# A scratch tensor of split V weights in HBM, stored by quarters so that each quarter is loaded in whole rows

### What is the reference?

```python
def attn(x, W):                     # x: 2048 x 1024 for one batch element
    kv = x @ W.T
    K, V = kv[..., :d], kv[..., d:]
    scores = einsum('bqd,bkd->bqk', x, K) + causal_mask
    return x + einsum('bqk,bkd->bqd', softmax(scores), V)

x = layernorm(x + attn(x, W))
x = layernorm(x + ffn(x, W_r, W_k, W_v, mu_r, mu_k))   # gated, three 1024 x 1024 matmuls
```

### What does the change do?

`wvp` becomes 512 x 4096 instead of 2048 x 1024, with the same number of elements. Row `q*128 + p` now holds, side by side, all 16 pieces (eight blocks, high and low) of 256 columns that partition `p` needs in quarter `q`. So the load of half a quarter takes 128 rows of 4 KB where it took 8 pieces of 512 B for each partition. A store of FSH or FSL, one DMA of 128 rows of 2 KB before, becomes four DMAs of 128 rows of 512 B each, all through `gdma`.

```diff
-    wvp_d = nc.dram_tensor("wvp", [2 * D, D], BF16, kind="Internal").ap()
+    wvp_d = nc.dram_tensor("wvp", [512, 4096], BF16, kind="Internal").ap()
...
-    wvp4 = wvp_d.rearrange("(c hl p) d -> p c hl d", hl=2, p=128)
-    wvp3 = wvp_d.rearrange("(chl p) d -> p chl d", p=128)
+    wvpP = wvp_d.rearrange("(q p) (chl x) -> q p chl x", p=128, x=256)
...
-        gdma(wvp4[:, j, 0, :], FSH3)
-        M[("spl_out", j)] = gdma(wvp4[:, j, 1, :], FSL3)
+        for qq in range(4):
+            gdma(wvpP[qq, :, j * 2, :], FSH3[:, qq * 256:(qq + 1) * 256])
+        for qq in range(4):
+            m_o = gdma(wvpP[qq, :, j * 2 + 1, :], FSL3[:, qq * 256:(qq + 1) * 256])
+        M[("spl_out", j)] = m_o
...
         M[("vw", q)] = dmago("dmk", WQ16[:, 0:8, :],
-                             wvp3[:, 0:8, q * 256:(q + 1) * 256])
+                             wvp_d[q * 128:(q + 1) * 128, 0:2048])
         M[("vwb", q)] = dmago("dmx", WQ16[:, 8:16, :],
-                              wvp3[:, 8:16, q * 256:(q + 1) * 256])
+                              wvp_d[q * 128:(q + 1) * 128, 2048:4096])
```

### Where does the old version spend its time?

One profiled execution on the slowest core, in us unless ns is written; L12 is line 12 of the kernel. 1 busy time (PEld: TensorE's weight loads), 2 busy tenths in 40 slices (PEclk: granted clock), 3 DMA queues, 4 the chain that ended last, 5 costly groups with the idle time before them and its releaser, 6 DMA issues.

```text
span 1795.0 us, 17816 instructions; the slowest of 8 cores (1789.7 to 1795.0 us)
## 1 busy us (share of the span) xinstructions
PE 1449.3 (81%) x7000; PEld 707.4 (39%) x7000; DVE 780.4 (43%) x1164; ACT 256.6 (14%) x303; POOL 32.9 (2%) x36
## 2 busy tenths in 40 slices
PE   0999898888788999988886530997997999889894
PEld 0444387775333444444442110443343334324340
DVE  4233232223544334333334479224653583467343
ACT  3010000000000000000001100321322223223310
POOL 0122000000000000000000000000000000000000
PEclk9999999998899999999998855998998999999997
DMA  6322200000000000000000000322152214224311
GB/s 206 94 71 76 53 3 23 25 24 1 0 1 1 0 1 1 1 1 1 1 1 1 0 0 24 106 86 79 49 151 70 88 54 151 71 59 123 103 57 47
DMA packets 41874, 85.36 MB, mean 48 GB/s; under 512 B 2624, under 2 KB 19136, under 8 KB 41792
## 3 DMA queue, kind: packets, MB, share of 16 engines
q1 hardware_dynamic: 35200, 67.45, 13.0%
q0 software_dynamic: 2432, 8.39, 1.6%
q10 hardware_dynamic: 4160, 8.39, 1.4%
HBM read 71.64 MB, written 12.58 MB: 47 GB/s over the span
## 4 chain that ended last, share of the span: by engine, by line
PE 75%; DVE 15%; ACT 4%; DMA 3%; issue 2%; DVEq 0%; SPq 0%; ACTq 0%
PE psAB L742 27%; PE psAB L350 12%; PE psV L432 11%; PE psAB L311 10%; PE psAB L267 9%; PE psT L555 2%; DMA X0F<-x 2%; DMA WQ<-wvp 1%; ACT PS L383 1%; DVE TB L790 1%; DVE T L820 1%; ACT T L783 1%; DVE X1F L620 1%; DVE T L613 1%; DVE T L814 1%
## 5 line engine op out<-in xcount | busy, mean ns | idle before, releaser
L742 PE MATMUL psAB<-TB,WFQB 128*128 128x512 bf16 x2304 | 523.3, 391 | 113.1 <-DVE WFQB L719 75.6
L742 PEld LDWEIGHTS psAB<-TB,WFQB 128*128 128x128 bf16 x2304 | 229.7, 100 | 409.9 <-issue 156.0
L311 PE MATMUL psAB<-WQ,X0H 128*128 128x256 bf16 x1024 | 176.3, 280 | 28.6 <-DMA WQ<-wvp 28.6
L719 DVE SCALAR_TENSOR_TENSOR WFQB<-WFQB,WFQE 128x1024 bf16<-128x1024 bf16 x96 | 117.0, 1223 | 186.1 <-ACT WFQB L715 184.7
L432 PE MATMUL psV<-VH,PT 128*128 128x512 bf16 x544 | 174.7, 419 | 27.4 <-DVE PT L417 27.4
L267 PE MATMUL psAB<-X0H,WQ 128*128 128x512 bf16 x512 | 153.9, 382 | 45.9 <-DVE WQ L245 45.9
L311 PE MATMUL psAB<-WQ,X0L 128*128 128x256 bf16 x512 | 143.5, 280 | 0.0
L715 ACT CAST WFQB<-WFQE 128x1024 bf16<-128x1024 f32 x96 | 99.9, 1040 | 283.7 <-PE psAB L742 225.6
L383 ACT ACTIVATE PS<-psAB,NEGM 128x512 f32<-128x512 f32 x40 | 27.1, 685 | 698.2 <-DVE NEGM L374 698.2
L350 PE MATMUL psAB<-KH,X0H 128*128 128x512 bf16 x320 | 121.5, 380 | 0.0
L350 PE MATMUL psAB<-KL,X0H 128*128 128x512 bf16 x320 | 121.5, 380 | 0.0
(11 more groups left out here) (139 smaller groups left out, 1165.2 us busy)
## 6 DMA issues: line engine op xcount, KB each, us to landing
WFQE<-wtr SPq DMA_DIRECT2D x32, 512.0 KB, 3.6
WFQE<-wtk SPq DMA_DIRECT2D x32, 512.0 KB, 3.7
WFQE<-wtv SPq DMA_DIRECT2D x32, 512.0 KB, 3.7
X0F<-x SPq DMA_DIRECT2D x4, 2048.0 KB, 12.4
y<-X1F ACTq DMA_DIRECT2D x4, 2048.0 KB, 9.5
WQE<-wat SPq DMA_DIRECT2D x8, 512.0 KB, 5.3
FSW<-wat POOLq DMA_DIRECT2D x8, 512.0 KB, 5.0
WQ<-wvp SPq DMA_DIRECT2D x8, 512.0 KB, 5.5
```

Source lines behind the costliest of these rows:

```text
L311: t.matmul(psAB.ap()[:, bank * 512: bank * 512 + 256], xw[:, cc, 1 + tc * 128: 1 + (tc + 1) * 128], WQ16[:, cc * 2 + wr, :], start=first, ...
L719: "vector", lambda v, s=s, h=h: v.scalar_tensor_tensor(WFQB4[:, :, s, 128:256], WFQB4[:, :, s, 0:128], -1.0, WFQE3[h][:, :, :], op0=ALU.mu ...
L742: t.matmul(psAB.ap()[:, bank * 512:(bank + 1) * 512], WFQB4[:, cc, s, wrow * 128:(wrow + 1) * 128], TB3[rhs_tb][:, cc, xofs: xofs + 512], ...
```

### How fast was the old version?

| | before |
|---|---|
| time, median of 3 | 1797.09 us (1796.81 to 1799.02) |
| profiled execution: its own time | 1796.72 us |
| profiled execution: span of the slowest core | 1795.0 us |
| PE busy | 1449.3 us (81%) |
| VectorE busy | 780.4 us (43%) |
| ScalarE busy | 256.6 us (14%) |
| GpSimd busy | 32.9 us (2%) |
| share of the chain that ended last: PE | 75% |
| of it DMA WQ<-wvp | 1% |

### Did it help?

Slower: a run takes 3.4% more time than it did.

The changed kernel takes 1861.83 us (median) and its own profiled execution has a span of 1860.2 us on the slowest core. Against the kernel before, the ratio is 1.0344 with a 95% interval of 1.0333 to 1.0355: slower by about 62 us (the kernel before has a median of 1799.65 us over all of its runs). (Every program here has some executions in which the cores of one die run at a lower clock; the ratios leave them out.)

The account below looks back on a forecast made before the run. The prediction took PE to bound the first 214 us, with GpSimd's serial store chain becoming the limit after the change. 1797 + 90 (later V load) - 6 (faster loads) gave about 1881 us, range 1854 to 1906.

Parts of the forecast that it names:

- the chain was hidden before and would become the limit: GpSimd's V-weight split: a block some 15 us under PE's 21, then 32 us, last store near 305 us, about +90 us.
- a quarter of the bytes saves little of a store: GpSimd's stores to `wvp`: 0.54 us issue plus about 2.3 us landing each, so eight cost 8 x 2.85 = 23 us.
- the rest of a block costs about 9 us: GpSimd's read, copy and subtract beside the stores: 9 us added to 23 us, making a block 32 us.
- The lower case of the prediction: GpSimd's chain with stores at 2.54 us and 8.2 us beside them: ends near 278 us, kernel about 1855 us.
- The upper case: GpSimd's chain with stores at 3.2 us, as in the slower pairs: ends near 330 us, kernel about 1907 us.
- K stalls too, but inside the same wait: ScalarE's V-weight copies stand ahead of later K weight splits, so K stalls, hidden in the wait; no size given.
- the four loads of the V quarters give back some 6 us: V loads with 4 KB rows: if 7.72 us become about 6, four loads give back some 6 us.
- The strongest other side: GpSimd's small stores land well under 1 us, eight fit PE's 21 us: about 1790 us; faster given 0.03.

### Why was the prediction right, and which terms were too large?

The main cause of the 62 us: GpSimd's stores of the split V weights wait for one another's landing, the change made eight of two in each block, and the chain of eight blocks grew from under to over the time that PE needs for K. A block went to 29.5 us in the mean against PE's 21.0, so the first V load started at 284.5 us instead of 214.7, and PE stood idle for 56.8 us before the V stage instead of 8.6. With the same eight stores issued without waits between them the kernel took 1795.16 us, ratio 0.9979 to the kernel before; with the stores alone cut into four, in the old layout, it took 1858.8 us.

*That the chain was hidden before and would become the limit* was right. In the kernel before the first V load waited for PE alone; in the changed one it waited 51.1 us for the last store after the K matmuls had ended. With four stores a block, at 19.7 us still under PE's 21.0, the kernel took 1794.63 us and lost nothing.

*That a quarter of the bytes saves little of a store* was right in kind and was the larger of the two terms that were mis-sized. A store was put at 2.85 us, 0.54 of issue and 2.3 of landing, the landing of a 256 KB store; eight were called 23 us. Most of the 64 KB stores took about 2.44 us, 0.54 and 1.90, but some took up to 5.3, and the mean was 2.64 us. Over 64 stores that is 168.8 us where 184 were forecast: 15 us too much. Had every store taken 2.44 us, the term would have been 28 us too large; the late landings, which the forecast did not foresee, took part of that back by luck.

*That the rest of a block costs about 9 us* was too high as well: read, copy and subtract took 8.1 us in the mean, 57.0 us in seven turns where 63 were forecast, although the kernel before had already shown 8.16 us. The two terms, 15 and 6 us, are the whole 21 us between the forecast end of the chain, 305 us, and the measured one, 283.9 us, and so nearly all of the difference between the forecast 1881 us and the measured 1861.83 us.

The lower case of the prediction, with stores of 2.54 us from a 64 KB load in the profile and 8.2 us beside them, gave 278 us and 1855 us and was nearer: a transfer of the same size and row length was the better row to go by, although it went the other way and from another queue. The upper case was worked out wrongly. Its store of 3.2 us was called that of the slower pairs, but it is half of 6.38 us, the faster of the two pairs that had been read (the other, 7.59 us, gives 3.8); and with 3.2 us a store the chain ends between 320 us (8.2 us beside the stores) and 326 us (9 us), so at 1902 us at most, not at 330 and 1907. The range's upper end, 1906 us, is that case's.

The Trainium skill, "DMA: Bandwidth & Descriptors", section "Anatomy of one DMA — SWDGE (gpsimd) path", states a fit of about 2.0 us plus the bytes over 436e3 for one such DMA. It puts most of the 2.0 us down to the receipt of the write. By the fit a 64 KB store costs an estimated 2.15 us and a 256 KB one 2.60 us. The trace agrees on the difference, 0.42 us measured (2.44 against 2.86 us, issue and landing of a typical store of each size) and 0.45 by the fit; both measured times lie some 0.3 us above it.

*That K stalls too, but inside the same wait*, was right: ScalarE took the copies of the V weights ahead of later K weight splits, K's last matmul moved from 213.7 to 232.4 us, and the V load waited 51.1 us more for the stores after K had ended.

*That the four loads of the V quarters give back some 6 us* fits the slowest cores, 25.21 to 18.89 us in sum, but by luck. It took the 7.72 us of one load, to become about 6, for all four (which makes 7 us, not 6), and that was the slowest such load on any core; over all cores the four loads went from 22.1 to 19.2 us in the mean, and two kernels with the new layout in which the stores are hidden were faster by 0.21% and 0.24% (ratios 0.9979 and 0.9976), about 4 us, with loads of 19.5 and 20.2 us. The gain is real, and less than what one slow core suggested; that the loads make up all of the 4 us was not shown.

The strongest other side, small stores that land in well under 1 us, did not occur: where each store waited for the one before, none landed in under 1.78 us from the end of its issue.

### What carries over to other kernels?

Where each DMA waits for the landing of the one before, count the DMAs and not the bytes: multiply the count by issue plus landing of the nearest size in the trace, and compare the chain with the engine that hides it. Here four stores a block kept the chain under PE's time and cost nothing; eight took it over and cost 62 us. Take the landings that came late into the sum: the mean store took 2.64 us where the typical one took 2.44. To rearrange data on the way to a scratch tensor, put many pieces into one DMA (two DMAs with 1024 pieces took 6.7 us) or issue the DMAs together and wait once (eight took 6.2 us); both kernels ran at 1794 to 1795 us, some 4 us under the kernel before. GpSimd's busy share of 3% did not say that it was off the path: its time went into waiting for landings.

### What did the runs show of the hardware?

- Size hardly mattered for these stores on GpSimd's queue: typically 1.90 us from the end of the issue for 64 KB and 2.32 us for 256 KB, with the latest at 4.8 and 4.1 us. Issue grew with the pieces in one DMA: 0.54 us for 128 of them, 0.72 for 256, 0.75 to 0.79 for 512.
- 512 B pieces cost these loads less than their number suggests: eight times fewer pieces, in rows of 4 KB, took the four loads of 1 MB from 22.1 to 19.2 us in sum, in the mean of the cores.
- In the old layout, with the stored rows 2 KB apart, many 64 KB stores landed in 1.78 to 1.82 us; in the new one, 8 KB apart, in 1.85 to 1.91 us. Over 64 stores that is some 5 us. Whether the distance of the rows is the cause was not tried.
